# All node statistics ahead of the first projected tile, gathers counted 24 back, and more rows gathered before the maxima, in a three-layer graph network

## The chip, the cores and the metric

One core of one Trainium2 chip runs the whole network in one launch. The metric is device time in microseconds of that core, as the median of runs. Engine names are those of the profile: PE (TensorE), DVE (VectorE), ACT (ScalarE), POOL (GpSimd, which also issues the indirect transfers) and SP (SyncE, which issues most plain ones).

## The reference, cut to what matters

2,500 nodes with 256 features, 40,000 edges sorted by their target node, plus one self loop per node in the attention layers.

```python
def gat_conv(x, src, dst, W, a_s, a_d, b, heads, ch):
    h = (x @ W).reshape(-1, heads, ch)
    al_s, al_d = einsum('nhc,hc->nh', h, a_s), einsum('nhc,hc->nh', h, a_d)
    e = leaky_relu(al_s[src] + al_d[dst], 0.2)
    m = segment_max(e, dst)
    ex = exp(e - m[dst])
    alpha = ex / segment_sum(ex, dst)[dst]
    return segment_sum(alpha[:, :, None] * h[src], dst) + b

h = maximum(layernorm(x), 0)
h1 = relu(gat_conv(h, src, dst, W1, ...))          # "layer a", 4 heads
x = x + gat_conv(h1, src, dst, W2, ...)            # "layer b", 1 head
h = maximum(layernorm(x), 0)
p = h @ W_node + b_node                            # "stage c"
m1 = p[src] * (edge_attr_64 @ W_dist + b_dist)     # the edge network
m2 = edge_attr_128 @ W_edge + b_edge
s = segment_sum(tanh(concat(m1, m2) @ W_comb), dst)
x = x + s / norm(s)
```

## The kernel before, in words

Every engine runs its own list of instructions in the order written; semaphores join them. The nodes are cut into 20 tiles of 128 (`NT`), the edges with the self loops into 336 steps of 128 (`STEPS`). The program runs in this order: layer a, layer b, stage c, edge network; all engines meet between them.

**Projection** (`project_nodes`, lines 745 to 969) turns node tiles into rows of a table in DRAM. In layer a and stage c it normalises first: DVE takes the statistics of four tiles (`prepare`), ACT their square root (`deviation`), DVE the reciprocal and shift (`finish`), ACT applies both with a relu, PE transposes and multiplies, DVE adds the bias into `k.nodes` (`keep`, line 926). In stage c `prepare` also adds layer b's sums into x (`add_sums`). PE has two output banks, so it can be two tiles ahead of `keep`. The loop of line 955 prepares two groups of four ahead: `prepare(g + 2)`, `finish(g + 1)`, the four `keep`s of group g, and then `beside`, which in layer a puts other preparation behind each group: comparisons that build a one-hot table of the edges (`compare`, line 545), tables that mark where a node's edges begin and end (`tables_vector`), and the list of gather indices (`rest_vector`). PE's part of that list (`rest_tensor`) stands ahead of the last group. SP stores four tiles at a time (line 835), behind whatever it issued before: among that, two transfers of zeros (line 414). Behind the last tile ACT stores the scores (`alpha`, line 881) and goes on with the later shares of the one-hot table (`compare_scalar`).

**Attention weights** (`edge_weights`): PE and DVE pick every edge's source score out of the one-hot table, DVE scans the maxima per node, and max rows go to DRAM. POOL meanwhile runs one list of indirect transfers, in this order. In layer a: `FIRST_GATHERS` rows of gathers once the table is stored, a wait for the starts of the nodes' edges (`find_starts`), 20 scatters of scores (line 1538), one transfer of first scores (`first`, line 1063), more gathers up to `NOW_A` (36); then a wait for the maxima, 20 gathers of maxima (line 1072), three of weights (line 1080), and all other gathers. Layer b is alike with the scatters first and `NOW_B` (24) gathers.

**Messages** (`sum_messages`): each step needs one gather of 128 table rows into a ring of 80. DVE (layer a, two steps at a time) or PE (layer b) waits for `rows.landed`, a count that POOL itself raises: before gather v is issued, POOL waits for gather v - `BEHIND` to land and adds one.

```python
    def gather(self, k, pool, table_dram, v):
        if v >= BEHIND:
            self.report(pool, v - BEHIND)
        pool.indirect_dma_start(self.ring[:, v % RING, :], ...)
```

After the last gather POOL reports the remaining `BEHIND` ones. PE also computes the edge network's products beside the messages, for 160 edge tiles in layer a and 153 in layer b, in the first 20 and 19 of the 21 turns of 16 steps.

Of the kernel before, what the change touches and what calls it, by code (L numbers as in the profile page):

```python
# [17 lines left out]
ALU = mybir.AluOpType  # L18
ACT = mybir.ActivationFunctionType
AX_X = mybir.AxisListType.X  # L20

P = 128
# [10 lines left out]
TE = 128  # L33
# [23 lines left out]
LANDING = 16  # L57
BEHIND = 12
# [18 lines left out]
FIRST_GATHERS = 4  # L77
NOW_A, NOW_B = 36, 24
# [12 lines left out]
EARLY_SHARES = 6  # L91
# [157 lines left out]
def prepare_edges(k, block, room, src, dst):  # L249
# [269 lines left out]
    def tables_vector(dve):  # L519
        link = links[0]  # L520
        dve.wait_ge(dst_in, 16 * 3)
        link(dve.tensor_copy(k.row_first[:, :], dst_w[:, 1:2]))
        link(dve.tensor_tensor(k.same[:, :], dst_w[:, 0:EC + 1], dst_w[:, 1:EC + 2], ALU.is_equal))
        link(dve.tensor_scalar(k.stop[:, :], k.same[:, :], -1.0, -NEG, ALU.add, ALU.mult))
        dve.tensor_tensor_scan(k.open[:, 0, :], k.stop[:, 0:EC], k.stop[:, 0:EC], 0.0, ALU.min, ALU.min)
        dve.tensor_tensor_scan(backwards(k.open[:, 1, :]), backwards(k.stop[:, 1:EC + 1]),
                               backwards(k.stop[:, 1:EC + 1]), 0.0, ALU.min, ALU.min)
        for n in range(2):
            link(dve.tensor_reduce(rowflag[:, n:n + 1], k.stop[:, n:n + EC], AX_X, ALU.min))
        dve.tensor_copy(rowflag4, bcast(rowflag, [[1, 2], [0, 4]])).then_inc(flag_ready, 1)  # L530
        dve.wait_ge(flag_ready, 1)
        dve.sem_inc(k.tables_ready, 1)

    def rest_vector(dve):
        dve.wait_ge(step_rows, 16 * 2 * VC)
        dve.tensor_copy(src_vf, src_v).then_inc(v_ready, 1)
        dve.tensor_tensor(dst_vf, dst_v, bcast(win, [[1, VC], [0, TE]]), ALU.subtract).then_inc(v_ready, 1)
        dve.wait_ge(v_turned, 1)
        dve.tensor_copy(k.step_src[:, :], ps_v[0].rearrange("p c v -> p (c v)")).then_inc(k.step_src_ready, 1)
        dve.wait_ge(v_turned, 2)  # L540
        dve.tensor_copy(k.step_dst[:, :], ps_v[1].rearrange("p c v -> p (c v)"))
        dve.wait_ge(flag_turned, 1)
        dve.tensor_copy(k.row_stop[:, :, :], ps_flags).then_inc(k.flags_ready, 1)
# [34 lines left out]
    return tables_vector, rest_tensor, rest_vector, compare, compare_scalar, find_starts  # L578
# [166 lines left out]
def project_nodes(k, name, block, room, x_in, sums_in, w, heads, table_dram, bias, bias_set=None, x_ready=None,  # L745
                  between=None, last_turn=None, beside=None, behind=None):
# [139 lines left out]
    @block.tensor  # L886
    def _(pe):
        def turn(v, s):
            pe.wait_ge(h_ready, v + 1)

            at_least(pe, ht_ready, v - 1)
            for c in range(2):
                last = pe.transpose(ps_t[s][:, c, :], h[:, s, c * P:(c + 1) * P], k.ident[:, :])
            last.then_inc(h_turned, 1)

        def project(v, s):
            pe.wait_ge(ht_ready, v + 1)
# [74 lines left out]
def edge_weights(k, name, H, block, room, alpha, table, step_ex, table_dram, rows, gathered, spread_out, attributes,  # L972
                 out_ready, alpha_out, stored, all_stored, compare=None, find_starts=None, fold=None):
# [85 lines left out]
    def _(pool):  # L1059
        pool.wait_ge(alpha_out, 16)  # L1060
        if compare:
            pool.wait_ge(k.tables_ready, 1)
        pool.indirect_dma_start(first, None, alpha_dram,
                                bass.IndirectOffsetOnAxis(ap=k.row_first[:, :], axis=0)).then_inc(first_in, 16)
# [30 lines left out]
    def _(pe):  # L1095
        pe.wait_ge(split, 7)
        for g in range(groups):
            share = g * G // SHARE
            if compare and g * G % SHARE == 0:
# [372 lines left out]
def attention_layer(k, name, H, x_in, sums_in, w, first_tile, tiles, gathered, inputs=None):  # L1472
# [11 lines left out]
    with k.nc.Block() as block:  # L1484
# [10 lines left out]
        between = last_turn = x_ready = compare = find_starts = fold = beside = behind = None  # L1495
        if inputs:
# [5 lines left out]
            tables, rest_tensor, rest_vector, compare, compare_scalar, find_starts = prepare_edges(k, block, edges_room, src, dst)  # L1502
# [3 lines left out]

            def beside(dve, g):
                if g == 2:
                    tables(dve)
                elif g < 4:  # L1510
                    for i in range(EARLY_SHARES // 3):
                        compare(dve, EARLY_SHARES // 3 * (g - g // 3) + i)
                if g == 3:
                    rest_vector(dve)

            def behind(act):
                for i in range(EARLY_SHARES, SHARES):
# [3 lines left out]
            last_turn = rest_tensor  # L1521
# [3 lines left out]
                                                                 last_turn, beside, behind)  # L1525

        @block.gpsimd
        def _(pool):
# [7 lines left out]
            for i in range(NT):  # L1536
# [8 lines left out]
                     spread_out, attributes, out_ready, alpha_out, stored, all_stored, compare, find_starts, fold)  # L1545
# [275 lines left out]
```

## Time and profile before

| | |
|---|---|
| median of 3 runs | 1629.19 us (1628.22 to 1631.98) |
| the profiled execution's own time | 1627.74 us |
| its span | 1626.0 us |
| busy share of the span | PE 75%, DVE 70%, POOL 69%, ACT 34% |
| layer a: to the first gather | 0 to 90.7 us |
| layer a: weights, then messages | 90.7 to 213, then 213 to 606 us |
| layer b: projection and weights, then messages | 606 to 731, then 731 to 1124 us |
| stage c | 1124 to 1170 us |
| edge network | 1170 to 1626 us |

Times in the rows below are microseconds from the span's start. In a timeline row the columns are start, duration, engine, line, operation, what is written and read, count, and in square brackets the idle time of the engine just before and what ended it. A row of windows gives a stretch, its length, the busy time (and count) of PE, PE's weight loads, DVE, ACT and POOL, PE's granted clock as a share of 2.4 GHz, the DMA engines' busy share and GB/s; of a single line, that line's busy time alone. No engine is busy all the time, so the stage is read first and then the wait that ends last in it.

### The profile page before, as it was taken

To read this page: it belongs to the slowest core of one execution; us is meant where nothing else is said; L and a number is where in the kernel's file an instruction comes from. 1 tells how busy PE (TensorE), PEld (TensorE's weight loads), DVE (VectorE), ACT (ScalarE), POOL (GpSimd) and SP (SyncE) were. 2 spreads that over 40 slices of the span, in tenths; PEclk is the share of its full clock that TensorE was granted. 3 is DMA by queue.
4 is the path that set the end of the run, shared out by engine and by line. 5 is a ranking of instruction groups with operands and counts; after the bars stand their busy time and mean duration, and the time that the engine had idled before them with its cause. 6 is when DMAs were issued, how large, how long until landed. Compare 5 with 4: busy or idle time off the path is not lost. (4 is left out here: it accounts for less than half of the span.)

```text
span 1626.0 us, 35047 instructions
## 1 busy us (share of the span) xinstructions
PE 1224.8 (75%) x7647; PEld 954.0 (59%) x7647; DVE 1130.8 (70%) x2895; ACT 548.4 (34%) x1462; POOL 1114.1 (69%) x1142
## 2 busy tenths in 40 slices
PE   3566079889897866709998888874588888888883
PEld 2456067777776644608876666642466666666662
DVE  7589677777776664426665555557488888888887
ACT  1383023333333213003433332311354444444443
POOL 6257777777777755577777777773177777777771
PEclk9778579999999977659999998996799999999997
DMA  7414368878887743319887777762277767777773
GB/s 198 156 33 147 81 180 242 237 232 235 236 236 212 213 116 66 93 41 288 260 244 223 223 226 219 227 182 61 88 239 208 208 205 206 208 207 207 206 208 78
DMA packets 251993, 299.80 MB, mean 184 GB/s; under 512 B 81796, under 2 KB 223476, under 8 KB 251263
## 3 DMA queue, kind: packets, MB, share of 16 engines
q1 hardware_dynamic: 192217, 180.48, 35.5%
q0 software_dynamic: 46800, 113.69, 27.1%
q10 hardware_dynamic: 12906, 4.81, 1.4%
q8 instruction: 30, 0.49, 0.1%
q14 instruction: 40, 0.33, 0.1%
HBM read 224.60 MB, written 74.59 MB: 184 GB/s over the span
## 5 line engine op out<-in xcount | busy, mean ns | idle before, releaser
L236 POOL DMA_INDIRECT ring<-atable_dram,step_src x336 | 340.5, 1013 | 140.4 <-issue 70.1
L1435 DVE TENSOR_TENSOR nodes<-bank,nodes 128x260 f32 (+1 forms) x672 | 285.9, 425 | 154.6 <-PE bank L1410 118.3
L236 POOL DMA_INDIRECT ring<-btable_dram,step_src x336 | 318.7, 948 | 102.4 <-issue 54.5
L1629 POOL DMA_INDIRECT ring<-node_dram,step_src x320 | 308.4, 964 | 97.6 <-issue 83.2
L1347 ACT ACTIVATE work<-bank 128x384 f32<-128x384 f32 x313 | 153.8, 491 | 481.3 <-PE bank L1392 475.5
L1410 PE MATMUL bank<-ring,work 128*128 (+1 forms) x672 | 200.7, 413 | 53.2 <-issue 37.6
L1410 PE MATMUL bank<-x_nodes,work 128*128 128x260 f32 x672 | 194.5, 414 | 54.2 <-DVE x_nodes L1451 53.9
L1679 PE MATMUL bank<-w_comb,ring 128*128 128x256 f32 x672 | 212.9, 399 | 0.2 <-ACT ring L1639 0.2
L1687 PE MATMUL bank<-ring 128*128 128x256 f32 x672 | 200.4, 380 | 0.4 <-ACT ring L1644 0.4
L1391 PE MATMUL bank<-w_edge_comb,work 128*128 128x256 f32 x626 | 190.8, 386 | 0.0
L1639 ACT ACTIVATE ring<-bank 128x128 f32<-128x128 f32 x336 | 93.2, 278 | 240.7 <-PE bank L1674 236.3
L1410 PEld LDWEIGHTS bank<-ring,work 128*128 128x128 f32 x672 | 115.0, 200 | 93.8 <-issue 69.2
L1410 PEld LDWEIGHTS bank<-x_nodes,work 128*128 128x128 f32 x672 | 118.2, 196 | 84.4 <-issue 55.9
L1456 DVE TENSOR_SCALAR work<-iota_n,step_dst,step_ex 128x128 f32<-128x128 f32 x336 | 119.7, 357 | 43.3 <-issue 43.2
L1674 PE MATMUL bank<-ident,ring 128*128 128x128 f32 x336 | 99.8, 298 | 63.8 <-DVE ring L1715 62.7
L1721 DVE TENSOR_TENSOR ring<-bank,ring 128x256 f32<-128x256 f32 x336 | 141.0, 420 | 2.3 <-PE bank L1679 1.8
L1737 DVE TENSOR_TENSOR nodes<-bank,nodes 128x256 f32 x336 | 139.2, 414 | 1.1 <-DVE nodes L1737 1.1
L1687 PEld LDWEIGHTS bank<-ring 128*128 128x128 f32 x672 | 127.7, 190 | 18.8 <-ACT ring L1644 1.5
L1644 ACT ACTIVATE ring<-ring 128x256 f32<-128x256 f32 x336 | 137.0, 408 | 0.9 <-DVE ring L1721 0.9
L1392 PEld LDWEIGHTS bank<-w_dist_ext,work 65*128 65x128 f32 x626 | 121.2, 194 | 18.4
L1339 ACT ACTIVATE work<-bank 128x256 f32<-128x256 f32 x313 | 118.5, 379 | 39.0 <-PE bank L1382 38.8
L1451 DVE TENSOR_TENSOR x_nodes<-ring,step_ex 128x520 f32 (+1 forms) x168 | 116.5, 694 | 19.4 <-POOLq L230 19.3
(232 smaller groups left out, 1780.8 us busy)
## 6 DMA issues: line engine op xcount, KB each, us to landing
ring<-parts_dram SPq DMA_DIRECT2D x336, 192.0 KB
parts_dram<-work SPq DMA_DIRECT2D x156, 384.0 KB, 3.0
x_nodes<-in_edge_attr_dram SPq DMA_DIRECT2D x40, 256.0 KB
hot<-in_edge_attr_dram SPq DMA_DIRECT2D x38, 256.0 KB
ring<-atable_dram,step_src POOLq DMA_INDIRECT x336
ring<-btable_dram,step_src POOLq DMA_INDIRECT x336
ring<-node_dram,step_src POOLq DMA_INDIRECT x336
x_nodes<-in_edge_attr_dram SPq DMA_DIRECT2D x40, 128.0 KB
```

The source lines that it names most:

```text
L236: pool.indirect_dma_start(self.ring[:, v % RING, :], None, table_dram, bass.IndirectOffsetOnAxis(ap=k.step_src[:, v:v + 1], axis=0)).then_ ...
L1347: act.activation(parts[:, slot, j % PAIR, :], ps_p[j % 2], ACT.Copy).then_inc(parts_ready, 1)
L1391: pe.matmul(ps_p[j % 2][:, 0:D], ea_t, k.w_edge_comb[:, :], start=False, stop=True)
L1392: pe.matmul(ps_p[j % 2][:, D:D + HID], ed_t, k.w_dist[:, :], start=True, stop=True).then_inc(parts_made, 1)
L1410: pe.matmul(ps[b], onehot[:, s % MSGS, :], msg[:, s % MSGS, :] if H > 1 else rows.of(TURN * batch + s), start=True, stop=True).then_inc(su ...
L1435: dve.tensor_tensor(to, ps[b], to, ALU.add).then_inc(added, 1)
L1629: pool.indirect_dma_start(node[:, v % RING, :], None, table_dram, bass.IndirectOffsetOnAxis(ap=k.step_src[:, v:v + 1], axis=0)).then_inc(n ...
L1644: act.activation(msg[:, s % MSGS, :], z[:, s % 2, :], ACT.Tanh).then_inc(msg_ready, 1)
L1679: pe.matmul(ps_z[s % 2][:, :], gated_t[:, s % 2, :], k.w_comb1[:, :], start=True, stop=True).then_inc(combined, 1)
L1687: pe.matmul(ps_s[b][:, :], onehot[:, b, :], msg[:, b, :], start=True, stop=True).then_inc(summed, 1)
L1721: dve.tensor_tensor(z[:, s % 2, :], ps_z[s % 2][:, :], parts[0:TE, s % RING, 0:D], ALU.add).then_inc(z_ready, 1)
L1737: dve.tensor_tensor(to, ps_s[s % MSGS][:, :], to, ALU.add).then_inc(added, 1)
```

## The change

`prepare` of all five groups now stands ahead of the first `keep` (with `finish` of groups 0 and 1), and `finish(g + 1)` ahead of group g. What `beside` did behind each group of four tiles is cut into one short piece behind each tile, at v = 0 to 18; DVE builds 5 shares of the one-hot table in ten halves (6 whole ones before) and ACT 11 (10 before). `rest_tensor` stands ahead of the third group, and PE's loop over the groups is written out where there is a norm. Landings are counted 24 gathers back, with 32 semaphores. 6 gathers stand ahead of the scatters in layer a; 40 (layer a) and 31 (layer b) ahead of the maxima; `first` stands behind the first four gathers of its loop.

```diff
-LANDING = 16
-BEHIND = 12
+LANDING = 32
+BEHIND = 24
-FIRST_GATHERS = 4
-NOW_A, NOW_B = 36, 24
+FIRST_GATHERS = 6
+NOW_A, NOW_B = 40, 31
-EARLY_SHARES = 6
+EARLY_SHARES = 5
...
+    def beside(dve, v):
         link = links[0]
+        if v == 0:
+            dve.wait_ge(dst_in, 16 * 3)
+            link(dve.tensor_copy(k.row_first[:, :], dst_w[:, 1:2]))
+            link(dve.tensor_tensor(k.same[:, :], dst_w[:, 0:EC + 1], dst_w[:, 1:EC + 2], ALU.is_equal))
+        elif v == 1:
+            link(dve.tensor_scalar(k.stop[:, :], k.same[:, :], -1.0, -NEG, ALU.add, ALU.mult))
+            dve.tensor_reduce(rowflag[:, 0:1], k.stop[:, 0:EC], AX_X, ALU.min)
+        elif v == 2:
+            dve.tensor_tensor_scan(k.open[:, 0, :], ...)
+        elif v == 3:
+            dve.tensor_tensor_scan(backwards(k.open[:, 1, :]), ...)
+        elif v == 4:
+            ...
+            dve.sem_inc(k.tables_ready, 1)
+        elif v == 5:
+            dve.wait_ge(step_rows, 16 * 2 * VC)
+            dve.tensor_copy(src_vf, src_v).then_inc(v_ready, 1)
+            dve.tensor_tensor(dst_vf, ...).then_inc(v_ready, 1)
+        elif v == 8:
+            dve.wait_ge(v_turned, 1)
+            dve.tensor_copy(k.step_src[:, :], ...).then_inc(k.step_src_ready, 1)
+        elif v == 9:
+            ...
+        elif v == 10:
+            ...
+        elif v < NT - 1:
+            compare(dve, v - 6 if v < 8 else v - 9)
...
-        if i % (SHARES // 4) == 0:
-            dve.wait_ge(hot_in[i * 4 // SHARES], 32)
-        part = k.hot[0:HOT, i * SHARE * P:(i + 1) * SHARE * P]
+        if i % (SHARES // 2) == 0:
+            dve.wait_ge(hot_in[i * 2 // SHARES], 32)
+        part = k.hot[0:HOT, i * SHARE * P // 2:(i + 1) * SHARE * P // 2]
...
-            if last_turn and isinstance(it, int) and it == groups - 1:
-                last_turn(pe)
+            if middle and it == 2:
+                middle(pe)
...
-        rolled(pe, groups, body)
+        if norm:
+            for g in range(groups):
+                body(g)
+        else:
+            rolled(pe, groups, body)
...
                 keep(v, s)
+                if beside:
+                    beside(dve, v)
...
             finish(dve, 0)
+            for g in range(2, groups):
+                prepare(dve, g)
+                if g == 2:
+                    finish(dve, 1)
             for g in range(groups):
-                if g + 2 < groups:
-                    prepare(dve, g + 2)
-                if g + 1 < groups:
+                if 0 < g < groups - 1:
                     finish(dve, g + 1)
                 body(g)
-                if beside:
-                    beside(dve, g)
...
-        pool.wait_ge(alpha_out, 16)
-        if compare:
-            pool.wait_ge(k.tables_ready, 1)
-        pool.indirect_dma_start(first, None, alpha_dram, ...).then_inc(first_in, 16)
         pool.wait_ge(stored, all_stored)
-        for v in range(FIRST_GATHERS if compare else 0, gathered):
+        already = FIRST_GATHERS if find_starts else 0
+        for v in range(already, gathered):
+            if v == already + 4:
+                pool.wait_ge(alpha_out, 16)
+                if find_starts:
+                    pool.wait_ge(k.tables_ready, 1)
+                pool.indirect_dma_start(first, None, alpha_dram, ...).then_inc(first_in, 16)
             rows.gather(k, pool, table_dram, v)
...
                 if share < EARLY_SHARES:
-                    pe.wait_ge(k.hot_ready, share + 1)
+                    pe.wait_ge(k.hot_ready, 2 * (share + 1))
```

## Rows read from the trace of the kernel before

**Rows 1.** The page, costliest groups: the gathers of layers a and b on POOL
```profile
L236 POOL DMA_INDIRECT ring<-atable_dram,step_src x336 | 340.5, 1013 | 140.4 <-issue 70.1
L236 POOL DMA_INDIRECT ring<-btable_dram,step_src x336 | 318.7, 948 | 102.4 <-issue 54.5
```

**Rows 2.** Line 1435, an add per step: stretch, length, busy (xcount), clock, DMA share, GB/s
```profile
340.00:380.00 40.00, 15.70 (x37) 1.00 0.82 235
540.00:580.00 40.00, 12.95 (x32) 1.00 0.73 210
780.00:820.00 40.00, 18.05 (x43) 1.00 0.87 259
940.00:980.00 40.00, 13.45 (x32) 0.97 0.78 225
```

**Rows 3.** Timeline of POOL in layer a
```profile
90.74 0.96 POOL L236 DMA_INDIRECT ring<-atable_dram,step_src  x1 [38.28 <-DMA atable_dram<-nodes]
100.83 1.02 POOL L1538 DMA_INDIRECT spread<-nodes,start_at  x1 [3.50 <-DVE start_at L576]
127.93 0.97 POOL L236 DMA_INDIRECT ring<-atable_dram,step_src  x1 [0.31 <-issue]
170.62 2.33 POOL L1072 DMA_INDIRECT work<-aw_max_rows,start_at  x1 [0.67 <-issue]
204.29 1.23 POOL L236 DMA_INDIRECT ring<-atable_dram,step_src  x1 [0.30 <-issue]
596.73 0.95 POOL L236 DMA_INDIRECT ring<-atable_dram,step_src  x1 [0.30 <-DMA ring<-atable_dram,step_src]
```

**Rows 4.** SP timeline; landings of line 835 up to 100 us; all engines 85 to 90
```profile
24.13 30.43 SPq L414 DMA_DIRECT2D spread<-ring  x1
...
DMA to landing us min/median/max: 3.0/3.4/9.7
...
85.00:90.00 5.00, 1.56 (x7) 0.96 (x6) 3.67 (x8) 2.54 (x2) 0.00 (x0) 1.00 0.37 110
```

**Rows 5.** DVE in layer a: line 926; timeline; all engines, first to last tile
```profile
L926 DVE TENSOR_TENSOR nodes<-bank,work x20: 426/436/438, 34.4 to 86.6; 128x268 f32<-128x268 f32 x20
...
38.57 0.44 DVE L926 TENSOR_TENSOR nodes<-bank,work 128x268 f32<-128x268 f32 x1 [0.69 <-PE bank L900]
47.07 0.44 DVE L926 TENSOR_TENSOR nodes<-bank,work 128x268 f32<-128x268 f32 x1 [3.15 <-PE bank L900]
49.29 0.44 DVE L926 TENSOR_TENSOR nodes<-bank,work 128x268 f32<-128x268 f32 x1 [1.78 <-PE bank L900]
...
34.30:87.10 52.80, 33.29 (x123) 24.72 (x121) 27.22 (x61) 15.11 (x36) 14.51 (x13) 0.77 0.44 143
```

**Rows 6.** POOL: the scatters; the reports of line 230 at 90 to 200 us; gather 12
```profile
L1538 POOL DMA_INDIRECT spread<-nodes,start_at x20: 982/982/1017, 100.8 to 125.3; - x20
...
L230 POOLq EVENT_SEMAPHORE  x33: 17/17/17, 122.5 to 198.8; - x33
...
137.96 0.95 POOL L236 DMA_INDIRECT ring<-atable_dram,step_src  x1 [0.30 <-DMA ring<-atable_dram,step_src]
```

**Rows 7.** Timeline of DVE: the last pair of steps in layer a
```profile
601.62 0.70 DVE L1451 TENSOR_TENSOR x_nodes<-ring,step_ex 128x520 f32<-128x520 f32 x1 [1.27 <-POOLq L230]
```

**Rows 8.** Timeline of POOL in layer b: the first gather of maxima and the last gather
```profile
691.44 1.01 POOL L1072 DMA_INDIRECT work<-bw_max_rows,start_at  x1 [8.95 <-DMA bw_max_rows<-work]
1116.29 1.09 POOL L236 DMA_INDIRECT ring<-btable_dram,step_src  x1 [0.30 <-issue]
```

**Rows 9.** Stage c: timeline of DVE; all engines during the fourth group's statistics
```profile
1137.77 0.29 DVE L926 TENSOR_TENSOR nodes<-bank,bn_row 128x128 f32<-128x128 f32 x1 [2.20 <-PE bank L900]
1139.05 0.29 DVE L926 TENSOR_TENSOR nodes<-bank,bn_row 128x128 f32<-128x128 f32 x1 [0.99 <-PE bank L900]
...
1141.80:1145.00 3.20, 0.00 (x0) 0.00 (x0) 3.20 (x14) 0.00 (x0) 0.00 (x0) 1.00 0.28 82
...
1165.10 0.29 DVE L926 TENSOR_TENSOR nodes<-bank,bn_row 128x128 f32<-128x128 f32 x1 [0.47 <-PE bank L900]
```

More of the change, by code:

```diff
@@ L517, in _ @@
         dve.tensor_copy(node_f, node_i).then_inc(tile_idx, 1)
-    def tables_vector(dve):
+    def beside(dve, v):
         link = links[0]
[L521 to L543, printed above, removed]
+        if v == 0:
[6 more added lines that the diff above has]
+        elif v == 2:
+            dve.tensor_tensor_scan(k.open[:, 0, :], k.stop[:, 0:EC], k.stop[:, 0:EC], 0.0, ALU.min, ALU.min)
+        elif v == 3:
+            dve.tensor_tensor_scan(backwards(k.open[:, 1, :]), backwards(k.stop[:, 1:EC + 1]),
+                                   backwards(k.stop[:, 1:EC + 1]), 0.0, ALU.min, ALU.min)
+        elif v == 4:
+            link(dve.tensor_reduce(rowflag[:, 1:2], k.stop[:, 1:1 + EC], AX_X, ALU.min))
+            dve.tensor_copy(rowflag4, bcast(rowflag, [[1, 2], [0, 4]])).then_inc(flag_ready, 1)
+            dve.wait_ge(flag_ready, 1)
+            dve.sem_inc(k.tables_ready, 1)
+        elif v == 5:
+            dve.wait_ge(step_rows, 16 * 2 * VC)
+            dve.tensor_copy(src_vf, src_v).then_inc(v_ready, 1)
+            dve.tensor_tensor(dst_vf, dst_v, bcast(win, [[1, VC], [0, TE]]), ALU.subtract).then_inc(v_ready, 1)
+        elif v == 8:
+            dve.wait_ge(v_turned, 1)
+            dve.tensor_copy(k.step_src[:, :], ps_v[0].rearrange("p c v -> p (c v)")).then_inc(k.step_src_ready, 1)
+        elif v == 9:
+            dve.wait_ge(v_turned, 2)
+            dve.tensor_copy(k.step_dst[:, :], ps_v[1].rearrange("p c v -> p (c v)"))
+        elif v == 10:
+            dve.wait_ge(flag_turned, 1)
+            dve.tensor_copy(k.row_stop[:, :, :], ps_flags).then_inc(k.flags_ready, 1)
+        elif v < NT - 1:
+            compare(dve, v - 6 if v < 8 else v - 9)
@@ L576, in find_starts @@
         dve.tensor_tensor(k.start_at[:, :], start, has, ALU.add).then_inc(k.start_ready, 1)
-    return tables_vector, rest_tensor, rest_vector, compare, compare_scalar, find_starts
+    return rest_tensor, beside, compare_scalar, find_starts
 def at_least(eng, sem, value):
@@ L745, in project_nodes @@
 def project_nodes(k, name, block, room, x_in, sums_in, w, heads, table_dram, bias, bias_set=None, x_ready=None,
-                  between=None, last_turn=None, beside=None, behind=None):
+                  between=None, middle=None, beside=None, behind=None):
     cols = w.shape[2]
@@ L972, in edge_weights @@
 def edge_weights(k, name, H, block, room, alpha, table, step_ex, table_dram, rows, gathered, spread_out, attributes,
-                 out_ready, alpha_out, stored, all_stored, compare=None, find_starts=None, fold=None):
+                 out_ready, alpha_out, stored, all_stored, find_starts=None, fold=None):
     W = 2 * H
@@ L1059, in _ @@
     def _(pool):
-        pool.wait_ge(alpha_out, 16)
-        if compare:
-            pool.wait_ge(k.tables_ready, 1)
-        pool.indirect_dma_start(first, None, alpha_dram,
-                                bass.IndirectOffsetOnAxis(ap=k.row_first[:, :], axis=0)).then_inc(first_in, 16)
-        pool.wait_ge(stored, all_stored)
-        for v in range(FIRST_GATHERS if compare else 0, gathered):
+        pool.wait_ge(stored, all_stored)
+        already = FIRST_GATHERS if find_starts else 0
[4 more added lines that the diff above has]
+                    pool.wait_ge(k.tables_ready, 1)
+                pool.indirect_dma_start(first, None, alpha_dram,
+                                        bass.IndirectOffsetOnAxis(ap=k.row_first[:, :], axis=0)).then_inc(first_in, 16)
             rows.gather(k, pool, table_dram, v)
@@ L1098, in _ @@
             share = g * G // SHARE
-            if compare and g * G % SHARE == 0:
+            if find_starts and g * G % SHARE == 0:
                 if share < EARLY_SHARES:
-                    pe.wait_ge(k.hot_ready, share + 1)
+                    pe.wait_ge(k.hot_ready, 2 * (share + 1))
                 else:
@@ L1493, in _ @@
             pool.memset(ones_row[:, D // H:width:D // H + 1], 1.0).then_inc(ones_set, 1)
-        between = last_turn = x_ready = compare = find_starts = fold = beside = behind = None
+        between = middle = x_ready = find_starts = fold = beside = behind = None
         if inputs:
@@ L1501, in attention_layer @@
             fold_first, other_weights, *fold = load_weights(k, block, weights_room, x, *weights)
-            tables, rest_tensor, rest_vector, compare, compare_scalar, find_starts = prepare_edges(k, block, edges_room, src, dst)
+            rest_tensor, beside, compare_scalar, find_starts = prepare_edges(k, block, edges_room, src, dst)
             def between():
                 block.vector(fold_first)
[L1507 to L1514, printed above, removed]
             def behind(act):
@@ L1519, in behind @@
                 other_weights(act)
-            last_turn = rest_tensor
+            middle = rest_tensor
             x_ready = k.x_in
@@ L1524, in attention_layer @@
                                                                  table_dram, ones_row, ones_set, x_ready, between,
-                                                                 last_turn, beside, behind)
+                                                                 middle, beside, behind)
         @block.gpsimd
@@ L1544, in attention_layer @@
         edge_weights(k, name + "w_", H, block, Room(k.work[:, :]), alpha, table, step_ex, table_dram, rows, gathered,
-                     spread_out, attributes, out_ready, alpha_out, stored, all_stored, compare, find_starts, fold)
+                     spread_out, attributes, out_ready, alpha_out, stored, all_stored, find_starts, fold)
         sum_messages(k, name + "s_", H, block, Room(k.work[:, :]), table_dram, table, step_ex, rows, gathered,
```

## The prediction

> **What bounds the kernel now.** I read the page's list of costliest groups first, then the windows of single lines, then the timelines of the stages that the change touches. POOL's gathers are the largest group of layers a and b: 336 of 1.013 us in a, 336 of 0.948 us in b [rows 1]. In b the idle time ahead of them is 102.4 us, 0.30 for each: POOL never pauses longer once gathering. In a it is 140.4 us, of which one wait for the table's store is 38.28 [rows 3]; the rest is again 0.30 each. So POOL has no slack inside a run of gathers; only its start and the waits between its runs can move.
>
> The consumers show the same. In layer a 37 steps are added in 40 us in mid-course and 32 late; in b 43 early and 32 later [rows 2]. A free consumer takes 1.08 us per step in a and 0.93 in b; later it is held at POOL's rate of 1.25 to 1.31. Thus **both layers end when POOL ends**, plus what the consumer still has to do. In a POOL's last gather starts at 596.73 and ends at 597.7; the last pair of steps starts at 601.62, released by a report of POOL's [rows 3, 7].
>
> **Layer a, POOL's start.** The first gather waits until 90.74 for the store of the table [rows 3], which follows the last projected tile at 86.6 [rows 5]. The tiles come in bursts: inside a burst one takes 1.13 us (0.69 idle plus 0.44) or 2.22 (1.78 plus 0.44), and ahead of a burst DVE idles 3.15 us more, since it has taken statistics and compared in between while PE starved [rows 5]. In the whole stretch of 52.8 us DVE is busy 27.22 us and PE 33.29. With the statistics first and short pieces behind the tiles, neither engine has to wait for a block of the other: DVE's 27.2 us less the two groups of statistics (moved ahead, two at about 1.8 us) and one share of six come to some 22, or 1.1 us per tile, beside PE's 1.13. I take 1.25 us per tile, so the 20th tile at 34.4 + 0.4 + 20 x 1.25 = 60 us. The two statistics groups lie beside the first tile's way through ACT and PE (3.2 us of DVE idle at that place) and cost 0.4.
>
> But the store does not follow at once. SP sits in its second transfer of zeros from 24.13 for 30.43 us, until 54.6, whatever DVE does; the first store landed 9.7 us behind its issue at 54.6, so at 64.3, behind the zeros [rows 4]. Two stores are in by then. The other three follow: a lone one takes 37% of 5 us, 1.85 us of all DMA engines [rows 4], so 64.3 + 5.6 = 69.9. The scores' small pieces share the engines; I add 0.8. POOL starts at 70.7, **20.0 us earlier**. The chain is as late as SP allows: tiles done anywhere before 66 us give the same.
>
> **Layer a, up to the maxima.** Before, 79.9 us pass from POOL's first gather to its first gather of maxima at 170.62 [rows 3]. Out go the 3.50 us wait for the nodes' starts [rows 3] (two more gathers stand there, and `find_starts` is done 13 us behind the last tile, at 73), 0.4 of the wait at 170.62, and one slow gather of the first four, 1.9 (they took 6.6 us, not 4.7). In come four gathers at 1.31 (392.4 us for 299 between 204.29 and 596.73 [rows 3]): 5.2. So 79.3 us, and maxima gathers start at 150.0, -20.6. Are the maxima there? Before, they came 0.4 us ahead of POOL; DVE's path behind the last tile is unchanged and moves by the tile's 26 us, less up to 6 for late scores in DRAM. That covers it. ACT's eleventh share costs nothing: it starts 26 us earlier too. `first`, behind four gathers, is needed only behind the picks. From there POOL has four gathers fewer left: **POOL ends layer a 25.8 us earlier**, at 571.9.
>
> **Counting 24 back.** This part adds nothing to POOL's pace: its gaps of 0.30 us are the same where a landing is named as the releaser [rows 3], so the old wait held nothing up. It delays the consumer. POOL's sequencer runs ahead of its transfers: the first report, ahead of gather 12 in the program, ran at 122.5, when the 18th of 20 scatters began (100.8 to 125.3 at 1.29 us each); gather 12 itself ran at 137.96 [rows 6]. Between lie the last three scatters, `first` and gathers 4 to 11: **twelve transfers queued**. So gather v + 24 is handed over only when gather v + 12 starts, and v is reported 12 x 1.31 = 15.7 us behind its start; before, as soon as it had landed, about 4.9 us behind (596.73 to 601.62). In mid-course this shifts the consumer and costs nothing. At the end it does: the last 24 reports come when gather 335 is handed over, as gather 323 begins, 13 x 1.31 = 17.0 us before POOL ends, at 554.9. From there 24 steps at 1.08 us: the last pair starts at 580.8. With prompt reports it would be 601.62 - 25.8 = 575.8. **Cost 5.0 us**; layer a ends 20.8 us earlier.
>
> The Trainium skill, Advanced Engine Details and Errata, section Engine Queue Depths, gives GpSimd a queue of 8. No row here shows 8; the rows above show 12, and the measurement decides. By 8, the reports would come four transfers later and the sum would be some 10 us worse, by an estimate from that page; a rival below prices it from rows.
>
> **Layer b.** POOL waits 8.95 us for the maxima at 691.44 [rows 8]. Seven more gathers at 1.25 us, 8.8, fill that wait, and POOL has seven fewer left: -8.8. `first` no longer holds the first four gathers, but the maxima bound what follows, so that is worth 0 (at most 1.3 if four gathers slow the scores). The reports: POOL ends at 1117.4 - 8.8 = 1108.6; the count for step 311 comes 13 x 1.25 before, at 1092.3; 24 steps at 0.93 end at 1114.6, where a prompt count, 3.9 us behind POOL's end as in a (601.62 - 597.7), gives 1112.5. Cost 2.1. **Layer b: -6.7 us.**
>
> **Stage c.** DVE takes statistics of groups 4 and 5 between bursts, 3.20 us for the fourth [rows 9], about 2.5 for the fifth, which adds no sums for later tiles. Put first, they delay the first tile from 1137.8 by 3.4 us (2.2 of DVE's idle there is used up), to 1141.2. Then nothing starves: 1.28 us per tile (0.99 + 0.29) at the clock of 1.2 GHz, 0.76 (0.47 + 0.29) at 2.4 [rows 9]. Two tiles wait in PE's banks; with six more at 1.28 and twelve at 0.76 the last comes at 1158.3 where it was 1165.7 (1165.10 plus the last 0.6): -7.4. Bounds: all slow 1164.5 (-1.2), all fast 1155.2 (-10.5). No row shows after how many tiles the clock would rise here; I take a value between, since [rows 5] shows both levels in bursts no longer than this one. **-7.5 us.**
>
> The moved `rest_tensor` makes PE wait, ahead of tile 8, for DVE's piece behind tile 5; PE's tiles 8 and later queue behind it and DVE waits for them. PE can be two tiles ahead, so this costs at most that piece, 1 us, and the tiles have 6 us to spare before SP's stores bind. It is taken at 0, as are PE's written-out loops and 16 more semaphores to clear. The edge network from 1170 on is untouched.
>
> **Sum.** 1627.74 - 20.8 - 6.7 - 7.5 = 1592.7 against the profiled execution's own time. The runs' median is 1.45 above it, so 1594.2: **1594 us**.
>
> **Rivals.** *Reports are prompt after all* (if the queue does not hold reports back, or the consumer catches up): 5.0 and 2.1 come back, and stage c may be all fast; about 1586. For: the consumer is faster than POOL. Against: the twelve queued transfers are counted in rows.
>
> *Reports are later still*, by four transfers: 4 x 1.31 in a and 4 x 1.25 in b, 10.2 us: 1604. That is what the skill's page named above would make of it. Against: [rows 6].
>
> *PE's clock stays at 1.2 GHz* in layer a's projection: 2.22 us per tile, the last at 34.4 + 19 x 2.22 + 0.4 = 77, the store at 80: 9.5 us of POOL's start lost, and 6 in stage c: 1604 to 1609. For: 0.77 of full clock in that stretch [rows 5]. Against: the bursts themselves rise to 1.13 us per tile within a few tiles.
>
> *Slower:* with up to 24 gathers in flight instead of 12, each gather gets dearer on POOL. Its place is the 601 gathers behind the maxima (296 and 305); 35 us of gain are lost at 0.058 us each, the point from which it decides. Layer a's mean of 1.013 against b's 0.948 [rows 1] shows that such a difference exists; at 0.1 us each, 60 us, the time is 1654. Against: POOL's gaps show that the count never throttled it, so what is in flight does not change.
>
> *The change does not do what it says:* a wait within a piece (landed step rows, one-hot parts) stops DVE between tiles as the blocks did. POOL's start would then move by 10 rather than 20 us: 1604. All those loads were issued before 54 us, most much earlier.
>
> **Chances.** The forecast with its bounds 0.50, prompt reports 0.15, later reports 0.10, slow clock or stopped pieces 0.16, nearly nothing left 0.03, slower 0.06. 0.2% is about what a measurement of this kernel can tell from no change. Faster by more than that is 0.91, within it 0.03, slower 0.06. The range of 8 in 10 runs from the prompt case with an early store, 1583, to the slow clock's 1609.
>
> **What would show it.** Right: POOL's first gather of layer a near 71, `find_starts` done before the sixth gather ends, no wait of 3.5 us; the last tile near 60; maxima gathers near 150 and, in b, no wait of 9 us there; at the end of a, DVE running 24 steps without waits for POOL; last tile of stage c some 7 us earlier. Wrong: a first gather after 76, consumers that still wait for POOL's last gather in both layers, a mean gather above 1.05 us, or tiles of 2.2 us throughout.

## The result, and the profile after

The changed kernel takes 1609.61 us (median of 4 runs, 1608.92 to 1612.33) beside 1630.15 for the kernel before (median of 4): a ratio of 0.9877, 95% interval 0.986 to 0.9894. It is faster by some 20 us. I had forecast 35 (1594 us, range 1583 to 1609), so the time fell just outside the range. The profiled execution took 1608.92 us, its span is 1606.9 (1626.0 before).

First the part that went as forecast. Timelines of the kernel after: VectorE's last projected tile of layer a, then POOL's first gather, its first gather of maxima, the first gather behind them, and its last gather of the layer, beside [rows 3, 5].

```profile
57.36 0.42 DVE L942 TENSOR_TENSOR nodes<-bank,work 128x268 f32<-128x268 f32 x1
...
71.56 0.96 POOL L236 DMA_INDIRECT ring<-atable_dram,step_src  x1 [19.69 <-DMA atable_dram<-nodes]
...
154.56 2.13 POOL L1092 DMA_INDIRECT work<-aw_max_rows,start_at  x1 [0.30 <-issue]
...
185.85 1.23 POOL L236 DMA_INDIRECT ring<-atable_dram,step_src  x1 [0.30 <-issue]
...
590.39 0.95 POOL L236 DMA_INDIRECT ring<-atable_dram,step_src  x1 [0.30 <-issue]
```

The last tile comes at 57.4 (86.6 before, 60 forecast), POOL starts 19.2 us earlier (20.0 forecast), and when gathers go on behind the maxima, at 185.85, POOL is still 18.4 us ahead, with four gathers more behind it. At its last gather, though, it is only 6.3 us ahead (590.39, 596.73 before). Those 18.4 us, with four gathers of 1.31 us done ahead of time, less the 6.3 that are left, make some 17 us lost between 186 and 591 us, inside a run of gathers that no wait interrupts.

The page's groups of gathers, beside [rows 1], and the windows of layer a's gathers alone in the kernel after (columns: the stretch, its length, POOL's busy time in these gathers and their number, TensorE's granted clock, DMA share, GB/s):

```profile
L236 POOL DMA_INDIRECT ring<-atable_dram,step_src x336 | 359.4, 1070 | 121.8 <-issue 101.2
L236 POOL DMA_INDIRECT ring<-btable_dram,step_src x336 | 319.0, 949 | 105.8 <-issue 87.7
```
```profile
315.00:365.00 50.00, 38.42 (x39) 1.00 0.81 235
365.00:415.00 50.00, 38.42 (x39) 1.00 0.82 240
415.00:465.00 50.00, 39.33 (x36) 1.00 0.73 208
465.00:515.00 50.00, 39.64 (x35) 1.00 0.65 190
515.00:565.00 50.00, 39.89 (x34) 1.00 0.65 185
```

The same view of the kernel before, its last full window:

```profile
515.00:565.00 50.00, 38.42 (x39) 0.93 0.73 210
```

A window counts the gathers cut by its edges too, so the means here are of those that start in a stretch. From 215 to 415 us a gather takes 1.00 us on average, and the kernel before stays near that to the end (1.01 from 425 to 575 us). In the kernel after, from some 430 us on, POOL does 34 to 36 in a window where it did 39, and is busy for longer: the gaps of 0.30 us stay, the gathers themselves become dearer, 1.18 us each from 425 to 575 us. Layer b's stay at 0.949.

What is different from 430 us on can be seen in the timelines of VectorE and POOL side by side. Kernel after, late in layer a; L1471 is the consumer's multiply of one pair of steps:

```profile
502.57 0.70 DVE L1471 TENSOR_TENSOR x_nodes<-ring,step_ex 128x520 f32 x1 [1.07 <-POOLq L230]
502.63 1.47 POOL L236 DMA_INDIRECT ring<-atable_dram,step_src  x1 [0.30 <-issue]
...
504.40 0.95 POOL L236 DMA_INDIRECT ring<-atable_dram,step_src  x1 [0.30 <-issue]
...
505.60 0.70 DVE L1471 TENSOR_TENSOR x_nodes<-ring,step_ex 128x520 f32 x1 [0.23 <-POOLq L230]
505.65 1.46 POOL L236 DMA_INDIRECT ring<-atable_dram,step_src  x1 [0.30 <-issue]
```

The consumer has caught up: each multiply waits for a report of POOL's (L230), and the multiply starts 0.05 to 0.06 us ahead of a gather, in most rounds from 436 to 574 us. The gather that starts with the multiply takes 1.46 us, the next one 0.95 to 1.01. A pair takes 3.06 us where it would take 2.5.

The kernel before has such gathers too, but by chance only. There the multiply is L1451; two of them late in layer a, with the gathers beside them:

```profile
494.16 0.70 DVE L1451 TENSOR_TENSOR x_nodes<-ring,step_ex 128x520 f32 x1 [2.25 <-POOLq L230]
494.28 1.40 POOL L236 DMA_INDIRECT ring<-atable_dram,step_src  x1 [0.30 <-issue]
...
495.99 1.00 POOL L236 DMA_INDIRECT ring<-atable_dram,step_src  x1 [0.31 <-issue]
496.09 0.69 DVE L1451 TENSOR_TENSOR x_nodes<-ring,step_ex 128x520 f32 x1
```

Sorted by how far behind a multiply's start they start, rounded to 0.1 us, while that multiply runs, the gathers of layer a between 215 and 600 us are (after 0.5 us they take 0.95 and are left out):

```
start behind the multiply's, us   0.0   0.1   0.2   0.3   0.4   0.5   no VectorE work running
before: gathers                     1     9     6     4     9    49   118
        mean us                  1.48  1.39  1.31  1.20  1.10  0.98   0.95
after:  gathers                     2    41     4     -     6    37    92
        mean us                  1.47  1.46  1.34     -  1.11  0.98   0.95
```

Start and duration add up to a constant, about 1.5 us: a gather that starts beside a multiply ends as if it waited until some 0.13 us ahead of the multiply's end and then took its usual 0.95. The same is seen beside a longer instruction of VectorE with both operands in SBUF, ahead of the maxima in the kernel after: the gather below ends 0.95 us behind a point 0.12 ahead of that instruction's end.

```profile
142.10 2.43 DVE L1219 TENSOR_TENSOR work<-work 128x1280 f32<-128x1280 f32 x1
142.73 2.63 POOL L236 DMA_INDIRECT ring<-atable_dram,step_src  x1 [0.30 <-issue]
```

Most of the gathers that the table leaves out start beside the compare of a pair (128x256, also two operands in SBUF, 0.42 us) and take 1.03 on average in both kernels. In the kernel before 29 gathers start in the first 0.45 us of a multiply, in the kernel after 53, and most of these in its first 0.1 us, where the hold is dearest.

The other stages, by the first VectorE work of each next stage (611.77 before, 605.16 after for layer b; 1124.36 and 1112.46 for stage c), the first gather of the edge network (1169.61 and 1148.84) and the end: layer a -6.6 us, layer b -5.3, stage c -8.9, edge network +1.7. Sum -19.1, the difference of the spans.

### The profile page after: what moved, and what is told of

It is laid out like the page before. It is cut to its first block and busy times, and to the rows that moved or that the text cites. A ratio compares the mean times of both kernels' runs of the same rounds, so it can differ in the third digit from the quotient of the medians.

```text
span 1606.9 us, 35011 instructions
## 1 busy us (share of the span) xinstructions
PE 1206.5 (75%) x7647; PEld 930.2 (58%) x7647; DVE 1130.1 (70%) x2899; ACT 551.6 (34%) x1464; POOL 1132.1 (70%) x1142
## 5 line engine op out<-in xcount | busy, mean ns | idle before, releaser
L236 POOL DMA_INDIRECT ring<-atable_dram,step_src x336 | 359.4, 1070 | 121.8 <-issue 101.2
L1455 DVE TENSOR_TENSOR nodes<-bank,nodes 128x260 f32 (+1 forms) x672 | 286.1, 426 | 145.4 <-PE bank L1430 106.7
L1430 PE MATMUL bank<-x_nodes,work 128*128 128x260 f32 x672 | 190.7, 407 | 70.8 <-DVE x_nodes L1471 70.7
L1430 PE MATMUL bank<-ring,work 128*128 (+1 forms) x672 | 206.8, 405 | 48.8 <-issue 29.2
L1430 PEld LDWEIGHTS bank<-ring,work 128*128 128x128 f32 x672 | 106.8, 192 | 102.5 <-issue 79.9
L1471 DVE TENSOR_TENSOR x_nodes<-ring,step_ex 128x520 f32 (+1 forms) x168 | 116.8, 695 | 33.7 <-POOLq L230 33.7
```

Of the source, the lines that this page charges most:

```text
L236: pool.indirect_dma_start(self.ring[:, v % RING, :], None, table_dram, bass.IndirectOffsetOnAxis(ap=k.step_src[:, v:v + 1], axis=0)).then_ ...
L1430: pe.matmul(ps[b], onehot[:, s % MSGS, :], msg[:, s % MSGS, :] if H > 1 else rows.of(TURN * batch + s), start=True, stop=True).then_inc(su ...
L1455: dve.tensor_tensor(to, ps[b], to, ALU.add).then_inc(added, 1)
```

## The experiments

Two theories stand against each other at first, and a third beside them. LOCK: VectorE's multiply, which reads two operands from SBUF, holds up a gather that starts beside it until it is nearly over, and counting 24 gathers back ties the multiply's start to a gather's start. FLIGHT: up to 24 gathers in flight make each one dearer. START: the earlier start does it. Each run was timed beside the kernel before on its own chip, so ratios are compared (changed kernel: 0.9877).

**12 gathers back** (the rest of the change stays)

```diff
-LANDING = 32
-BEHIND = 24
+LANDING = 16
+BEHIND = 12
```

> The changed kernel with landings counted 12 gathers back on 16 semaphores again; all else of the change stays. Theory LOCK: counted 24 back, a report runs exactly when a gather starts, so once the consumer has caught up its multiply of 128x520 starts 0.06 us ahead of a gather and holds it for 0.5 us. Counted 12 back, reports come with the landings, at mixed phases: gathers of layer a after 425 us take about 1.00 us on average again (1.17 in the changed kernel), POOL ends layer a near 574, the last add of layer a near 582, and the time falls by about 19 us to near 1590. Rival FLIGHT: 24 in flight make each gather dearer whatever the phase: the same fall. Rival START: the dearer gathers come from the earlier start and stay: only the later reports come back, 4 us in a and 2 in b, near 1604. Under each, the projection of layer b may lose the 4 us that it gained, if PE's clock is low there again.

1598.89 us, ratio 0.9794 (0.9777 to 0.9811). The window of its late gathers reads as that of the kernel before:

```profile
515.00:565.00 50.00, 38.42 (x39) 0.93 0.67 198
```

POOL's last gather of layer a ends at 574.1, as expected (574). START falls: the start is as early as in the changed kernel and the gathers are cheap. But the time fell by 13 us (0.83% of 1630), not 19. In the profiled execution, the fastest of the five (1594.19 us), the rest shows at the end of layer b: the next stage starts 14.1 us behind POOL's last gather there, 10.4 in the changed kernel. A later run takes that up.

**24 gathers back in the kernel before** (nothing else of the change)

```diff
-LANDING = 16
-BEHIND = 12
+LANDING = 32
+BEHIND = 24
```

> The kernel before with only the count changed, 24 gathers back on 32 semaphores. LOCK: its consumer catches up near 460 us, and from there to 583 some 40 pairs of gathers are dearer by 0.4 us each: 16 us, and 4 to 6 us for later reports, less up to 4 for PE's clock at the start of layer b: near 1647. FLIGHT: gathers are dearer from 215 us on and in layer b too, by 0.06 us over 600: near 1665. START: only the later reports, near 1634. My prediction on record counted 5.0 + 2.1 us for this part: 1637.

1658.89 us, ratio 1.0157 (1.0142 to 1.0173): by itself this part makes the kernel 26 us slower. Layer a's gathers take 1.089 us on average, and

```profile
515.00:565.00 50.00, 39.78 (x34) 1.00 0.65 186
```

34 in the last full window, as in the changed kernel. The window from 415 to 465 us already has 35, earlier than the 460 I had assumed; until then 39 or 40 per window, and layer b's mean is 0.950. FLIGHT wanted dearer gathers from 215 us on and in layer b as well; they are dearer only where the consumer waits for POOL and multiplies.

**The wait ahead of the compare** (24 back)

```diff
+                    dve.wait_ge(rows.landed, v + 2)
                     dve.tensor_tensor(onehot[:, m:m + 2, :], ...
-                    dve.wait_ge(rows.landed, v + 2)
                     dve.tensor_tensor(msg[:, m:m + 2, :], ...
```

> The changed kernel, 24 back, with the consumer's wait for POOL's report moved ahead of the compare of the pair (128x256), so that the multiply of 128x520 starts 0.3 us behind the report and not with it. LOCK: the held gathers take about 1.15 us where they take 1.46, the other of each pair 0.95: a pair 2.70 us where it is 3.06, over some 47 pairs -17 us: near 1593. FLIGHT and START: the count and the start are as they were, so nothing changes: 1608 to 1611.

1600.33 us, ratio 0.9806 (0.9793 to 0.982). The number of gathers in flight is that of the changed kernel, and 38 stand in the last window:

```profile
515.00:565.00 50.00, 38.73 (x38) 1.00 0.75 215
```

So FLIGHT falls: it is the phase that costs. Held gathers took 1.14 where 1.15 was expected, but not by the multiply, as a round shows (L1469 is the compare):

```profile
518.16 0.43 DVE L1469 TENSOR_TENSOR work<-iota_n,step_dst 128x256 f32<-128x256 f32 x1 [0.68 <-POOLq L230]
518.26 1.14 POOL L236 DMA_INDIRECT ring<-atable_dram,step_src  x1 [0.30 <-issue]
518.50 0.69 DVE L1471 TENSOR_TENSOR x_nodes<-ring,step_ex 128x520 f32 x1
```

The gather starts beside the compare and ahead of the multiply; it ends 0.95 us behind a point some 0.13 ahead of the compare's end. The shorter instruction holds it for less. The gain was 12 us, not 17: from the first gather behind the maxima to the end of POOL's layer a 392.1 us are needed and not 405.5, 13 less.

**One add ahead of compare and multiply** (24 back; of a pair's two adds, the first)

```diff
+                    dve.wait_ge(rows.landed, v + 2)
+                    add(v - SUM_LAG, ...)
                     dve.tensor_tensor(onehot[:, m:m + 2, :], ...
-                    dve.wait_ge(rows.landed, v + 2)
                     dve.tensor_tensor(msg[:, m:m + 2, :], ...
-                    add(v - SUM_LAG, ...)
```

> The changed kernel, 24 back, with the order of a pair on VectorE as: wait for the report, one add from PSUM, the compare, the multiply, the other add. The multiply then starts 0.7 us behind a gather's start. LOCK: no gather is held while the consumer waits for POOL: all gathers after 425 us near 0.95 to 0.98 us, a pair 2.5 us where it is 3.06, some 47 pairs: -24 us, near 1586, unless the order makes the consumer slower while it catches up. FLIGHT and START: no change, 1608 to 1611.

1591.81 us, ratio 0.9754 (0.9741 to 0.9767). Its window, and a pair from the timelines (the multiply is L1473 here, L1455 the add):

```profile
515.00:565.00 50.00, 38.04 (x40) 1.00 0.76 220
...
522.18 0.43 DVE L1455 TENSOR_TENSOR nodes<-bank,nodes 128x260 f32 x1 [0.80 <-POOLq L230]
522.28 0.95 POOL L236 DMA_INDIRECT ring<-atable_dram,step_src  x1 [0.30 <-issue]
...
522.86 0.69 DVE L1473 TENSOR_TENSOR x_nodes<-ring,step_ex 128x520 f32 x1
...
523.53 0.95 POOL L236 DMA_INDIRECT ring<-atable_dram,step_src  x1 [0.30 <-issue]
```

The report still comes just ahead of a gather's start, but now an add follows it, which reads one operand from PSUM, and holds nothing up. The multiply runs in the middle of a gather and is nearly over when the next one starts, 0.67 us behind it. Both gathers take 0.95, a pair 2.50 us. The same 24 in flight, the same work, some 20 us less (0.9877 to 0.9754).

**The multiply in two instructions** (24 back, the changed kernel's order)

```diff
-                    dve.tensor_tensor(msg[:, m:m + 2, :], ...
+                    for i in range(2):
+                        last = dve.tensor_tensor(msg[:, m + i, :], ...
+                    last.then_inc(msg_ready, 1)
```

> The changed kernel, 24 back, with the multiply of 128x520 as two of 128x260, one behind the other. Theory LOCK, by instruction: a gather that starts beside a multiply is held until that one instruction ends, so the hold shrinks from 0.5 us to some 0.2: held gathers near 1.15 to 1.2 us, over some 47 pairs -13 us, less a little for more instructions: near 1597. Rival TRAFFIC: what slows a gather is VectorE's reading of as many bytes, in one instruction or two: held gathers stay at 1.4 to 1.5 us, near 1610.

1594.23 us, ratio 0.9788 (0.977 to 0.9805). From its timelines:

```profile
503.03 0.77 DVE L1472 TENSOR_TENSOR x_nodes<-ring,step_ex 128x260 f32 x2 [0.66 <-POOLq L230]
503.08 1.19 POOL L236 DMA_INDIRECT ring<-atable_dram,step_src  x1 [0.30 <-issue]
...
504.57 0.95 POOL L236 DMA_INDIRECT ring<-atable_dram,step_src  x1 [0.30 <-issue]
```

The two instructions take 0.77 us, longer than the one, and read as much; the gather that starts with the first takes 1.19 instead of 1.46. It is held for one instruction, and gets in before the second. TRAFFIC, the rival named above, falls.

**12 gathers back, on 32 semaphores**

```diff
-BEHIND = 24
+BEHIND = 12
```

> The changed kernel with landings counted 12 back, but still on 32 semaphores. In the run with 12 back on 16 semaphores the next stage starts 13.7 us behind POOL's last gather of layer a and 14.2 behind that of b, with VectorE done 5.7 and 8.4 us earlier. If that belongs to the count, it stays and the time is near 1598; if it belongs to the number of semaphores, b's 14.2 falls to some 10 and the time to 1592 to 1594. LOCK says nothing on it; late gathers of layer a stay near 1.00 us under it.

1589.3 us, ratio 0.9748 (0.9735 to 0.9762), 7.5 us less than 12 back on 16 semaphores (0.9794). Timelines of the end of layer a: POOL's last gather, VectorE's last add, and the first VectorE work of the next stage, first 12 back on 16 semaphores, then on 32:

```profile
573.12 0.94 POOL L236 DMA_INDIRECT ring<-atable_dram,step_src  x1 [0.30 <-DMA ring<-atable_dram,step_src]
...
581.64 0.43 DVE L1455 TENSOR_TENSOR nodes<-bank,nodes 128x260 f32 x1 [0.21 <-DVE nodes L1455]
587.79 0.06 DVE L833 MEMSET work<- 128x1 f32 x1 [5.72 <-PEq L163]
```
```profile
575.66 0.95 POOL L236 DMA_INDIRECT ring<-atable_dram,step_src  x1 [0.30 <-DMA ring<-atable_dram,step_src]
...
584.27 0.43 DVE L1455 TENSOR_TENSOR nodes<-bank,nodes 128x260 f32 x1 [0.21 <-DVE nodes L1455]
586.45 0.06 DVE L833 MEMSET work<- 128x1 f32 x1 [1.75 <-PEq L163]
```

On 16 semaphores the next stage starts 13.7 us behind the end of POOL's last gather, with VectorE idle for 5.7; on 32 it starts 9.8 behind, 1.75 behind the last add. In layer b it is 14.1 and 10.1. The kernel before, on 16 as well, has 14.1 at the end of a and only 7.0 at the end of b. What fills these stretches is an instruction of POOL's own at the end of the program's block, a drain behind its last report. The view of that line gives both layers' drains, shortest, median and longest in ns; 12 back on 16 semaphores, then on 32, then the kernel before (16):

```profile
L1504 POOLq DRAIN  x2: 8227/8592/8957, 578.0 to 1089.2; - x2
L1504 POOLq DRAIN  x2: 4143/4508/4873, 580.6 to 1087.2; - x2
L1484 POOLq DRAIN  x2: 1525/5039/8553, 601.6 to 1121.3; - x2
```

The drain of the changed kernel halves from 16 semaphores to 32, and 24 back, on 32, gives the same 4.14 and 4.87 us as 12 back. But the kernel before has one of 1.5 us on 16 semaphores, at the end of b, so their number is not all that sets it. What the drain waits for stays open.

**16 gathers back, one add first**

```diff
-BEHIND = 24
+BEHIND = 16
```

> The order with one add first, and landings counted 16 back on 32 semaphores. A landing comes 4 to 5 us behind a gather's start, a gather handed over 16 later starts to move 4 x 1.25 = 5 us behind it: reports are bound to gathers' starts, or nearly. LOCK: late gathers of layer a near 0.96 to 1.0 us as with 24 back, and reports 10 us earlier; since the end of layer a did not pay for late reports, the time is that of 24 back, 1589 to 1594. If late reports do cost 5 and 2 us as my prediction had it, 1585.

1589.2 us, ratio 0.9752 (0.9735 to 0.9769), the same as with 24 back in this order (0.9754). The next stage starts 9.9 us behind POOL's last gather of a and not 12.9; that is what counting eight further back costs there, 3 us, and other places take it back (POOL's wait for layer b's maxima is 5.7 us, 3.3 with 24 back).

**12 gathers back on 16 semaphores, one add first**

> The order of the pair with one add first, as in the run before that had it, and landings counted 12 back. LOCK: the reports come with landings, so phases are mixed and the late gathers of layer a take about 1.00 us, not the 0.95 of the locked harmless phase: 4 to 6 us more than with 24 back in the gathers; what the later reports cost at the end of layer a is nothing by the traces so far (the next stage starts 13.7 to 14.0 us behind POOL's last gather with 12 back, 12.8 with 24 back and this order). Near 1597, with more spread between runs than 24 back. My prediction on record would have it 7 us faster than with 24 back, for prompter reports: 1585.

1599.06 us, ratio 0.9818 (0.9799 to 0.9837). With 12 back, reports come with the landings, so the order fixes no phase: 39 gathers in the last window, as in the kernel before. The ends of the layers are those of 16 semaphores (13.5 and 14.2 us).

**Layer b's maxima behind 24 rows** (one add first, 24 back)

```diff
-NOW_A, NOW_B = 40, 31
+NOW_A, NOW_B = 40, 24
```

> The order with one add first, 24 back, and layer b's maxima behind 24 rows instead of 31. If POOL sets the pace of layer b, its wait for the maxima grows from 3.3 us to 12, and seven gathers of 1.25 us come behind them: 8.75 us slower, 1600.5. If the consumer sets the end of layer b, less than 3 us: 1592 to 1595.

1596.09 us, ratio 0.9794 (0.9778 to 0.9811), against 0.9754 with 31 rows: 6.5 us, give or take some 3. In its profile (1601.4 us, the longest of its five runs) POOL waits 16.0 us for the maxima, 3.3 with 31 rows. POOL sets layer b's pace, and the rows are worth about what seven gathers cost.

**All three pieces together** (one add first, two multiplies, 16 back)

> The three pieces that helped together: one add first, the multiply in two instructions, landings counted 16 back. While the consumer catches up (215 to 440 us) phases are mixed and gathers lie some 0.07 us above the undisturbed 0.95; LOCK says that shorter instructions hold them for less, so half of that goes for some 180 gathers: -5 us against the same without the split, near 1584. TRAFFIC: no gain, 1589 to 1592.

1600.34 us, ratio 0.9817 (0.9804 to 0.983): a miss by 16 us. From 425 to 575 us gathers of layer a take 1.00 us, 0.97 without the split, so the split is no gain where the order is already harmless. Its edge network starts earlier than any (1124.7, 1129.4 without the split), but takes 469.9 us instead of 458.5. All engines there, this kernel and then the one without the split (the clock is the third number from the right):

```profile
1130.00:1590.00 460.00, 374.17 (x1680) 288.03 (x1680) 363.73 (x1034) 202.97 (x679) 323.98 (x332) 0.92 0.65 194
```
```profile
1130.00:1580.00 450.00, 373.92 (x1680) 274.96 (x1680) 368.00 (x1027) 203.21 (x679) 325.19 (x336) 0.97 0.68 197
```

PE's clock is granted at 0.92 there on average, not 0.97. Why it falls in a stage that was not touched is not settled; it was not tried further.

## Why the prediction was wrong, point by point

**The step that failed** is "Counting 24 back. This part adds nothing to POOL's pace: its gaps of 0.30 us are the same where a landing is named as the releaser [rows 3], so the old wait held nothing up." The gaps did stay at 0.30 us. But I looked only at what POOL waits for, and not at what its own report sets off at that moment: VectorE's multiply, which held every other gather for 0.5 us over most of 140 us. I had even worked out that a report, 24 back, runs when a gather starts; the next thought, that VectorE's multiply then starts with that gather each time, is missing. "In mid-course this shifts the consumer and costs nothing" is where it should have stood. The price carried over, 1.31 us per gather, became 1.370 (405.5 us for 296 gathers from 185.85 to 591.34; 393.4 for 300 before): 17.3 us. The mean of 1.070 us was among my signs of a wrong forecast.

The mechanism of my slower rival, dearer gathers, was at work in layer a, but not for the reason given there: with 24 in flight and another order on VectorE they take 0.95. And the rival's price was put on 601 gathers, where only those behind a waiting consumer of layer a pay.

The rows that would have told it were in the trace of before: layer a's mean of 1.013 against b's 0.948 [rows 1], which I named and did not follow up, and gathers of 1.40 us beside a multiply.

The Trainium skill, SBUF — State Buffer, section Who interferes with whom, says that a VectorE elementwise operation on two tensors, both in SBUF, contends with GpSimd's reads, and that the one that starts first holds the shared ports for its whole instruction while the other is blocked. The runs agree for the multiply: 1.46 us beside one instruction of 0.70, 1.19 beside the first of two half as large, 0.95 beside an add that reads PSUM; only the last 0.13 us of the instruction hold nothing. That section of the Trainium skill also tells of a probe in which `tensor_tensor` did not stall DMA, and infers that making descriptors needs the shared write interface, which it does not take; here a `tensor_tensor` did hold up indirect transfers, and the measurement decides.

**The other terms.** Up to the maxima 83.0 us passed where I had 79.3: most gathers between 121 and 154 us took 1.1 to 1.3 and one 2.63 (shown above), beside VectorE's scans and its work on the maxima; the same hold, in a second place. Behind the maxima 2.4 us came back. The later reports were to cost 5.0 and 2.1, and on VectorE they nearly did: its last add ends 12.1 us behind POOL's last gather in a and 7.6 in b, where it was 8.0 and 5.7, so 4.1 and 1.9. That the consumer ran its last steps without a wait was right too. Wrong was that a layer ends with the consumer: it ends with whichever is later, the last add or POOL's drain. In a the drain came last before (8.55 us) and is over first now (4.14), so the next stage starts 13.8 us behind POOL's last gather, 14.1 before: the 32 semaphores, taken at 0, paid for the late reports, which was luck; with 12 back on 32 it starts 9.8 behind, so they do cost 4.0 there. In b the drain is 4.87 us where it was 1.5, and comes last now: 10.4 us, 7.0 before. Those 3.4 us are the drain's, not the reports'; 12 back on 32 semaphores has 10.1 as well. For a, then: -20.8 forecast, and +0.8 (start), +3.7, -2.4, +17.3 and -5.3 (end of the layer: -0.3 where I had +5.0) against it, give -6.7; measured -6.6.

**Right.** Layer b's rows, -8.8 forecast: from the first gather behind the maxima to the end of the last, 381.9 us were needed and not 390.7. POOL's wait for the maxima is below; in the kernel before it was 8.95 [rows 8]:

```profile
684.78 1.27 POOL L1092 DMA_INDIRECT work<-bw_max_rows,start_at  x1 [3.29 <-DMA bw_max_rows<-work]
```

`first`, moved, was worth 0: the stage's first gather comes 4.8 us earlier from the stage's start, the maxima at the same distance (79.6 and 79.7). Stage c, -7.5 forecast, gave -8.9. The start of its statistics, its first two tiles in one row, and its last, beside [rows 9]:

```profile
1112.46 0.06 DVE L833 MEMSET work<- 128x1 f32 x1 [2.80 <-PEq L163]
...
1129.27 0.46 DVE L942 TENSOR_TENSOR nodes<-bank,bn_row 128x128 f32<-128x128 f32 x2
...
1144.97 0.29 DVE L942 TENSOR_TENSOR nodes<-bank,bn_row 128x128 f32<-128x128 f32 x1 [0.35 <-PE bank L912]
```

No group's statistics stand between the tiles any more, and the last one comes 32.5 us behind the start of the stage; before it was 41.4. The rival of PE's slow clock is out in layer a: 57.4 us for the last tile, where it had 77. The edge network's +1.7 us, in no term of mine, is 320 gathers at 0.969 us and not 0.964.

## What to carry to other kernels

When a signal is moved, ask what it starts, and on whose start it will fall from then on: two engines that met by chance before can be locked together, and the dearest phase then costs in every round. Where one engine's instruction can hold up another's, read their times by their phase to each other, not by their mean; a mean 7% above that of a sister stage is worth following up. And the order of three instructions behind a wait can be worth as much as the whole change: one add first made 20 us of it, and counting 12 back on 32 semaphores gives the same 0.975 by one number.

## What the runs showed that I had not expected

A report counted 24 back comes 0.28 us ahead of the next gather's start in most rounds from 436 to 570 us, and the multiply that it releases 0.05 to 0.06; counted 12 back, reports come anywhere from 0 to 1.6 us ahead. A gather that starts beside the multiply or the compare ends as if held until 0.12 to 0.13 us ahead of that instruction's end and not slowed, in every trace of this case, whether the instruction takes 0.42 us or 0.70. Those that start 0.03 us or less behind such an instruction are not held: they take 0.95. The stretch between a layer's last gather and the next stage holds a drain of POOL's, and it depends on the number of semaphores of the landings (13.5 to 14.2 us on 16, 9.8 and 10.1 on 32, all counted 12 back in the changed kernel), for a reason that the trace does not show.
